# A four-layer gated decoder on one core: Gelu feed-forward without clamp and over-4 sum, a weight split moved, warm-up matmuls and some steps of attention moved ahead

### Which function is being tuned?

```python
def _L2_ffn_ref(x, w1, b1, w2, b2):
    MANT_BITS = 8
    _PWL_X = jnp.linspace(-4.0, 4.0, 33, dtype=jnp.float32)
    _PWL_Y = 0.5 * _PWL_X * (1.0 + jax.lax.erf(_PWL_X / jnp.sqrt(jnp.float32(2.0))))
    def float2fix(x, mantissa_bits):
        s = jnp.float32(2.0 ** mantissa_bits)
        q = jnp.round(x * s) / s
        return x + jax.lax.stop_gradient(q - x)
    def pwlin_gelu_basic(x, mantissa_bits_in, mantissa_bits_out):
        xq = float2fix(x, mantissa_bits_in)
        y = jnp.interp(xq, _PWL_X, _PWL_Y)
        y = jnp.where(xq > 4.0, xq, jnp.where(xq < -4.0, jnp.float32(0.0), y))
        return float2fix(y, mantissa_bits_out)
    h = jnp.einsum('bsd,df->bsf', x, w1) + b1
    h = float2fix(h, MANT_BITS)
    h = pwlin_gelu_basic(h, MANT_BITS, MANT_BITS)
    h = float2fix(h, MANT_BITS)
    out = jnp.einsum('bsf,fd->bsd', h, w2) + b2
    return float2fix(out, MANT_BITS)
...
x = x + jnp.tanh(g_xattn[0]) * _L0_xattn_ref(ctx_1024, ctx_1024, _layernorm(x, axis=-1), ...)
x = x + jnp.tanh(g_ffn[0]) * _L0_ffn_ref(_layernorm(x, axis=-1), ...)
... (the same for layers 1, 2 and 3)
```

### Which lines change?

- Feed-forward of layer 2: the clamp to +-1024 before the grid is dropped, the grid goes on beyond +-4 with Gelu itself, and the over-4 part (a relu, a rounding step, a sum) goes with it. The scaling by 256 moves into the rounding, which is two linked ScalarE steps now. The norm of sequence 1 comes after tile 1 instead of tile 0.
- `weights0_rest` (low part of the weights of feed-forward 0) moves from gather 3 to the head of layer 0.
- `keep_warm(6, 0)` before the query spreading of each attention, `keep_warm(4, 2)` after the third score tile of attention 1.
- In attention 2, the first pair of transposed scores of sequence 1 and their two exponentials come before the matmuls of the overwritten keys.
- The down products of feed-forwards 0, 1 and 3 do the low part of the input last and wait for it only there.
- In feed-forward 3, sequence 1, the router's exponential comes after two relus instead of before them.

```diff
+            def product_low_last(out, w_rest, w, r, r_rest, rest_ready, start=True, stop=True):
+
+                E.matmul(out, high(w_rest), high(r), start=start, stop=False)
+                E.matmul(out, w, high(r), start=False, stop=False)
+                pe.wait_ge(*rest_ready)
+                return E.matmul(out, w, r_rest, start=False, stop=stop)
...
                 last.then_inc(nT_done.sem, 1)
+                if (a, b) == (2, 1):
+                    pe.wait_ge(*nT_ready.after(a, b))
+                    scores_T(a, b, 0)
...
                     project_q(a, 0)
+                keep_warm(6, 0)
                 for g in range(G):
                     spread_q(a, 0, g)
                 for u in range(NT * G):
                     scores(a, 0, u)
                     if u == 2:
+                        if a == 1:
+                            keep_warm(4, 2)
                         norm_center(s, 1)
...
                 for n in range(0, H, 2):
-                    scores_T(a, 1, n // 2)
+                    if (a, n) != (2, 0):
+                        scores_T(a, 1, n // 2)
...
                 def down(j):                                  # ffn0
-                    pe.wait_ge(*lo_done(lo0_v, lo0_p, b, j))
+                    pe.wait_ge(*(hg_ready.after(b, j - 1) if j else gelu0.after(b, 0)))
...
-                    last = product(PSQ[6], F0("down")[:, j * 128:(j + 1) * 128], f0_hi[:, c], src, h_lo[:, j % 4, :],
-                                   start=j == 0, stop=j == 8)
+                    last = product_low_last(PSQ[6], F0("down")[:, j * 128:(j + 1) * 128], f0_hi[:, c], src, h_lo[:, j % 4, :],
+                                            lo_done(lo0_v, lo0_p, b, j), start=j == 0, stop=j == 8)
...
                 def down(n):                                  # ffn1, and ffn3 in the same way
-                    pe.wait_ge(*lo_done(lo1_v, lo1_p, b, n))
+                    pe.wait_ge(*hh_ready.after(b, n))
...
                 if (a, b) == (2, 1):                          # ScalarE
                     inverse_sums(2, 0)
+                    probabilities(2, 1, 0)
+                    probabilities(2, 1, 1)
                     act.wait_ge(*o_norm.after(2, 0))
...
                     act.wait_ge(*sum_ready.after(b, j))
+                    link(A.activation(hq(b, j), hq(b, j), ACT.Copy, scale=256.0, bias=MAGIC))
                     A.activation(hq(b, j), hq(b, j), ACT.Copy, bias=-MAGIC).then_inc(h2_ready.sem, 1)
...
-                    link(A.activation(hq(b, j), hq(b, j), ACT.Relu, bias=refl[:, 3:4]))
-                    A.activation(hq(b, j), hq(b, j), ACT.Copy, bias=MAGIC).then_inc(over_ready.sem, 1)
-                    if m == 1:
-                        norm_rstd(5, 1)
                     if m == 7:
                         norm_rstd(6, 0)
                     if m:
                         rounded(m - 1)
+                    if m == 1:
+                        norm_rstd(5, 1)
...
             def ffn3(b):                                      # ScalarE
-                if b:
-                    router(2, b)
                 for n in range(32):
+                    if b and n == 2:
+                        router(2, b)
...
                 positions(1, 1)                               # VectorE, layer 0
+                weights0_rest()
                 one_hots(0)
                 for n in range(U):
                     weighted(n)
-                    if n == 3:
-                        weights0_rest()
...
-                n, t = hq(b, j), qt(j)
+                n = hq(b, j)
                 link(V.tensor_scalar(n, n, MAGIC, -MAGIC, ALU.add, ALU.add))
-                link(V.tensor_scalar(t, n, -1024.0, 1024.0, ALU.max, ALU.min))
                 if m >= 4:
                     dve.wait_ge(*gelu2.after(0, m - 4))
-                link(V.tensor_scalar(floored(j), t, -31.5, MAGIC64, ALU.add, ALU.add))
-                V.scalar_tensor_tensor(qt(j), floored(j), MAGIC64, t, ALU.subtract, ALU.subtract
+                link(V.tensor_scalar(floored(j), n, -31.5, MAGIC64, ALU.add, ALU.add))
+                V.scalar_tensor_tensor(qt(j), floored(j), MAGIC64, n, ALU.subtract, ALU.subtract
                                        ).then_inc(q2_ready.sem, 1)
...
-                link(V.scalar_tensor_tensor(d, d, -1.0 / 64, y01(j, 0), ALU.mult, ALU.add))
-                dve.wait_ge(*over_ready.after(b, j))
-                V.scalar_tensor_tensor(hq(b, j), d, 256.0, hq(b, j), ALU.mult, ALU.add).then_inc(sum_ready.sem, 1)
+                V.scalar_tensor_tensor(hq(b, j), d, -1.0 / 64, y01(j, 0), ALU.mult, ALU.add).then_inc(sum_ready.sem, 1)
...
-                    if m == 0:
+                    if m == 1:
                         norm_scale(5, 1)
...
-                    if b and n < 3:
-                        router(2, b, 6, ((1,), (2, 3), (4,))[n])
+                    if b and 1 <= n < 4:
+                        router(2, b, 6, ((1,), (2, 3), (4,))[n - 1])
```

More of the change, by code:

```diff
@@ L418, in bass_flamingo_gated_layers_kernel @@
         b2_ready = signal("b2_ready", 1)
-        over_ready = signal("over_ready", B, 4)
         sum_ready = signal("sum_ready", B, 4)
@@ L1169, in down @@
                     e = n // 2
-                    pe.wait_ge(*lo_done(lo1_v, lo1_p, b, n))
+                    pe.wait_ge(*hh_ready.after(b, n))
                     if n % 2 == 0 and e >= 2:
                         pe.wait_ge(*yg_ready.after(0, b, e - 2))
-                    product(PSQ[4 + e % 2], F1("w2")[:, n * 128:(n + 1) * 128],
-                            f1_hi[:, 4096 + n * 128:4096 + (n + 1) * 128], hid2[:, n % 4, :], h_lo[:, n % 4, :],
-                            start=n % 2 == 0, stop=n % 2 == 1).then_inc(dn1_done.sem, 1)
+                    product_low_last(PSQ[4 + e % 2], F1("w2")[:, n * 128:(n + 1) * 128],
+                                     f1_hi[:, 4096 + n * 128:4096 + (n + 1) * 128], hid2[:, n % 4, :], h_lo[:, n % 4, :],
+                                     lo_done(lo1_v, lo1_p, b, n), start=n % 2 == 0, stop=n % 2 == 1
+                                     ).then_inc(dn1_done.sem, 1)
                 for n in range(16):
@@ L1254, in down @@
                     e, j = n // 4, n % 4
-                    pe.wait_ge(*lo3.after(b, n))
+                    pe.wait_ge(*relu3.after(b, n))
                     if j == 0 and e >= 2:
@@ L1259, in down @@
                         pe.wait_ge(*yg_ready.after(1, 0, 6 + e))
-                    product(PSQ[4 + e % 2], F3B("w2")[:, n * 128:(n + 1) * 128],
-                            f3_hi[:, 4096 + n * 128:4096 + (n + 1) * 128], hid2[:, n % 4, :], h_lo[:, n % 4, :],
-                            start=j == 0, stop=j == 3).then_inc(dn3_done.sem, 1)
+                    product_low_last(PSQ[4 + e % 2], F3B("w2")[:, n * 128:(n + 1) * 128],
+                                     f3_hi[:, 4096 + n * 128:4096 + (n + 1) * 128], hid2[:, n % 4, :], h_lo[:, n % 4, :],
+                                     lo3.after(b, n), start=j == 0, stop=j == 3).then_inc(dn3_done.sem, 1)
                 if b == 0:
@@ L1528, in attention @@
                 for n in range(H):
-                    probabilities(a, 1, n)
+                    if a != 2 or n >= 2:
+                        probabilities(a, 1, n)
                     if n == 5:
@@ L1700, in _ @@
             P.memset(refl[:, 2:3], 0.25 - MAGIC64 / 256)
-            P.memset(refl[:, 3:4], -1024.0)
             P.memset(refl[:, 7:8], -1e-9)
```

### Where does the old version spend its time?

How to read it: one execution, slowest core, us unless ns; L and a number is a source line. 1 busy time by engine, 2 the same in 40 slices (tenths; PEclk the granted TensorE clock), 3 DMA queues, 4 the chain that set the end, 5 groups by cost and what they waited for, 6 DMA issues and landing times.

```text
span 621.2 us, 7993 instructions
## 1 busy us (share of the span) xinstructions
PE 547.2 (88%) x2951; PEld 219.8 (35%) x2977; DVE 416.6 (67%) x793; ACT 299.7 (48%) x511; POOL 37.6 (6%) x56
## 2 busy tenths in 40 slices
PE   8979999898979999998996988873688899998996
PEld 3323344433334434333332323220243333343342
DVE  2883999869553556677776551689776467487667
ACT  3622333155635346434335545797544454653553
POOL 4000000023200000221221000000000000000000
PEclk9986999989899999998998899966799799999999
DMA  6694662057010000000000000000000000000000
GB/s 186 159 200 118 170 179 87 0 220 314 1 30 1 1 1 1 1 1 0 2 1 1 0 1 0 1 1 0 0 1 1 1 1 2 0 1 17 1 0 18
DMA packets 6201, 26.74 MB, mean 43 GB/s; under 512 B 1354, under 2 KB 2922, under 8 KB 4178
## 3 DMA queue, kind: packets, MB, share of 16 engines
q1 hardware_dynamic: 6162, 26.22, 14.4%
HBM read 25.53 MB, written 0.69 MB: 42 GB/s over the span
## 4 chain that ended last, share of the span: by engine, by line
PE 65%; DVE 19%; issue 6%; ACT 6%; DMA 2%; POOL 1%; DVEq 0%; POOLq 0%; ACTq 0%
PE ps L581 8%; PE ps L583 8%; PE ps L582 7%; PE ps L684 4%; PE ps L946 4%; PE ps L949 3%; PE ps L936 3%; PE ps L937 3%; PE ps L595 3%; DVE early L2076 3%; DMA work<-i_rows 2%; PE ps L881 2%; PE ps L605 2%; PE ps L1085 2%; PE ps L889 2%
## 5 line engine op out<-in xcount | busy, mean ns | idle before, releaser
L1759 DVE TENSOR_TENSOR work<-work 128x512 bf16<-128x512 f32 x96 | 66.2, 695 | 35.8 <-ACT work L1651 26.7
L1651 ACT ACTIVATE work<-ps,f_sb 128x512 f32<-128x512 f32 x64 | 43.3, 687 | 38.6 <-PE ps L583 38.6
L2076 DVE TENSOR_REDUCE early<-ps 128x4 f32<-128x308 f32 x96 | 40.7, 476 | 27.0 <-PE ps L889 17.3
L581 PE MATMUL ps<-xn,arena 128*128 128x512 bf16 x124 | 48.7, 393 | 1.6 <-DVE work L2340 1.2
L583 PE MATMUL ps<-xn,arena 128*128 128x512 bf16 x127 | 49.7, 391 | 0.1
L684 PE MATMUL ps<-work,early 78*32 78x512 bf16 x640 | 45.6, 405 | 4.5 <-DVE work L1856 4.1
L582 PE MATMUL ps<-xn_lo,arena 128*128 128x512 bf16 x127 | 48.6, 383 | 0.5 <-issue 0.3
L1482 ACT ACTIVATE work<-ps 77x512 f32<-77x512 f32 x64 | 34.6, 588 | 24.1 <-PE ps L937 24.0
L936 PE MATMUL ps<-work,early 128*77 128x512 bf16 x96 | 38.0, 396 | 2.9 <-ACT work L1468 2.7
L581 PE MATMUL ps<-work,arena 128*128 128x512 bf16 x93 | 36.5, 392 | 4.5 <-DVE work L1759 2.1
L1596 ACT ACTIVATE work<-ps 128x512 f32<-128x512 f32 x32 | 19.0, 597 | 41.8 <-PE ps L583 41.7
(11 more groups left out here) (344 smaller groups left out, 1036.2 us busy)
## 6 DMA issues: line engine op xcount, KB each, us to landing
work<-i_rows SPq DMA_DIRECT2D x20, 640.0 KB, 5.8
arena<-f3big SPq DMA_DIRECT2D x1, 4096.0 KB, 22.0
arena<-f SPq DMA_DIRECT2D x1, 3076.0 KB, 12.6
f_sb<-f SPq DMA_DIRECT2D x1, 1160.0 KB, 7.3
arena<-att SPq DMA_DIRECT2D x1, 772.5 KB, 7.5
early<-f SPq DMA_DIRECT2D x1, 514.5 KB, 12.7
x<-xT SPq DMA_DIRECT2D x2, 256.0 KB, 3.4
outT<-x SPq DMA_DIRECT2D x2, 256.0 KB, 2.0
```

The costliest lines, as they stand in the source:

```text
L581: E.matmul(out, w, high(r), start=start, stop=False)
L1651: A.activation(hid2[:, n % 4, :], PSQ[n % 4], ACT.Relu, bias=F3("b1")[:, n:n + 1]).then_inc(relu3.sem, 1)
L1759: ins = V.tensor_tensor(out, src, high(src), ALU.subtract)
L2076: V.tensor_reduce(nmx[:, b, t, HG * g:HG * g + HG], score_bank(b, u)[:, 0:HG * M].rearrange("p (h m) -> p h m", h=HG), AX.X, ALU.max, nega ...
```

### How fast was the old version?

| | before |
|---|---|
| median of 3 runs | 620.49 us (619.88 to 623.22) |
| the profiled execution | 623.06 us, span 621.2 us |
| granted TensorE clock, mean | 0.944 |
| PE busy | 547.2 us (88%) |
| DVE busy | 416.6 us (67%) |
| ACT busy | 299.7 us (48%) |
| POOL busy | 37.6 us (6%) |
| chain that ended last | PE 65%, DVE 19%, issue 6%, ACT 6%, DMA 2% |

### What was expected?

The prediction saw TensorE busy 547 of 621 us, but the change acting mostly where another engine or the clock sets the pace. Terms of -5, -5, -3 and -1.5 sum to -14.5 us, 606; predicted 606.5 us, range 598 to 614.

### Did it help?

Change in run time: -3.5%.

| | before | after |
|---|---|---|
| median | 621.86 us (4 runs) | 600.12 us (4 runs, 598.99 to 603.23) |
| the profiled execution | 623.06 us, span 621.2 | 599.21 us, span 597.3 |
| granted clock, mean | 0.944 | 0.981 |

The ratio is 0.9654 (95% interval 0.9594 to 0.9714): about 21.5 us faster, 17.8 to 25.2.

What follows compares the result with a forecast made beforehand.

Steps and rivals of the forecast that it cites:

- The wait in layer 0 and the clock behind it: Layer 0, TensorE's wait before a one-hot and the 13 us at clock 0.50 after it: 2 us plus 3, so -5.
- Halving it: Layer 0, the slow clock after the wait: counted as 3 us, for a clock that falls later or not.
- The shift at the head: Head of layer 0: one-hot 0 comes 2.1 us later, but behind warm-up matmuls, so it costs about 0.4 us.
- the walk along both queues: Gelu feed-forward of layer 2, queues followed tile by tile: the next normalised input comes about 5 us earlier, -5.
- The fear that the rounding chain would eat the gain: Gelu feed-forward, within the opposing case of 622 us: longer rounding eats what VectorE saves; same time was given 0.05.
- The waits in the attentions: Attentions: warm-up matmuls fill waits of 1.8 us before slow stretches of 9 and 7 us; with scores ahead, -3.
- The low part last and the later router: Ends of the feed-forwards: products that wait for the low part last, and the later router, save -1.5 us.

### Why was the prediction right in direction and range, and too small?

The forecast was 606.5 us (598 to 614), from terms that add up to 14.5 us less than before. The kernel took 600.12 us, a ratio of 0.9654 (0.9594 to 0.9714), 21.5 us less.

**The main cause.** TensorE spends less time at half clock (about 23 us in the profile of the changed kernel against 70 in that of before), and VectorE has less to do where it sets the pace. Two parts of the change carry most of it. The weights' subtraction moved out of a wait in layer 0: alone it took 7.0 us off (ratio 0.9888). The Gelu part with fewer steps: alone 6.5 us (0.9896). Both together, with nothing else, took 15.7 of the 21.5 us (0.9749, 0.9698 to 0.9800). The other 5.8 us are the difference of two times whose intervals overlap. The traces show 1 us of it at the start of the last feed-forward's second sequence and 0.2 to 0.5 us by the order of the products in feed-forward 0. That the rest is slow-clock stretches that have become rarer is argued from the mean clocks, and no run isolates it: 0.959 to 0.975 in the four executions with the two parts, 0.974 to 0.981 in the four of the whole change.

**The wait in layer 0 and the clock behind it: mechanism right, size too small.** In the kernel before, TensorE waited 2.35 us before gather 4 (the fifth of layer 0's 20 gathers), and its clock was 0.50 for the next 13 us. The prediction took 2 us for the wait and 3 us for the clock, as if that stretch might only move. In the traces layer 0 is 8.9 us shorter with the move alone and 9.0 with the whole change. The 13 us of TensorE work at 0.50 are 6.5 us at 1.00; with the wait of 2.35 us that makes 8.9. So the whole stretch was given back. The kernel with the subtraction left in its place and ten warm-up matmuls put before gather 4 shows it best: the gather even came 1.8 us later in the stage, what lies behind it was 6.6 us shorter, and the kernel took 0.9892 of the time, as much off as by the move, within the intervals. The clock, not the wait, is the larger part. Halving it was the step that failed most. The 9 us are not had in every execution either. In three profiles, one with the warm-ups in the wait and two with the move, part of a slow stretch came back in layer 0. In the two with the move it came behind a longer wait of the next gathers (1.67 and 1.20 us, against 0.80 in the changed kernel's profile), and layer 0 gained 6.5 and 7.0 us; with the warm-ups in the wait it gained 4.8.

**The shift at the head costs nothing much: right.** The first one-hot of layer 0 came 1.7 us later, since the subtraction now stands before it, but the first gather waited only 0.21 us for it behind the warm-up matmuls and started at 28.41 us instead of 28.50; 0.4 us had been allowed.

**The Gelu part: the walk along both queues was right, and so was its size.** The forecast was 5 us, read off the queues of VectorE and ScalarE. Timed alone, the part gave 6.5 us, with 3.5 to 9.5 in the interval. Six profiles with the new steps have this stretch 4.7 to 6.1 us shorter than the profile of before, but five with the old steps differ among themselves too, from -0.3 to +2.1 us, and the averages of the two groups are 6.5 us apart. The spread goes with the clock: in all profiles but one, the more of the stretch ran at 0.50, the longer it was than others with the same code. How much that is can be worked out from a window as its length times twice what its clock lacks to 1.00, and profiles with equally much of it can be paired. The first two lines are the new steps alone and a kernel with the old steps, about 24 us at 0.50 each; the last two are the whole change without its scores ahead and the old steps in the kernel before, about 27 us each:

```profile
375.48:442.43 66.95, 48.94 (x178) 17.87 (x179) 41.97 (x71) 44.69 (x74) 0.00 (x0) 0.82 0.00 0
382.03:453.95 71.92, 47.09 (x177) 17.37 (x179) 50.76 (x87) 49.57 (x82) 0.00 (x0) 0.83 0.00 0
...
368.20:435.74 67.54, 51.24 (x185) 18.68 (x186) 41.98 (x71) 44.67 (x74) 0.00 (x0) 0.80 0.00 1
380.02:452.25 72.23, 48.75 (x177) 17.70 (x179) 50.77 (x87) 49.71 (x82) 0.00 (x0) 0.81 0.00 0
```

At equal clock the new steps are 5.0 and 4.7 us shorter. What goes beyond that came together with less slow clock, in this stretch and in others; whether the new steps bring that about is not shown. VectorE is no longer the only limit; these are its waits in the later part of the stretch, before and after (the engine's line, whom it waited for, us in total, times, longest):

```profile
DVE y_tmp L2400 <- PE ps L1218: 2.9, 1, 2.9
DVE xn L1767 <- ACT rstd L1323: 1.9, 1, 1.9
DVE work L2391 <- ACT work L1623: 0.3, 1, 0.3
```

```profile
DVE work L2405 <- ACT work L1641: 4.0, 2, 2.0
DVE y_tmp L2412 <- PE ps L1232: 2.9, 1, 2.9
DVE xn L1782 <- ACT rstd L1337: 0.5, 1, 0.5
```

VectorE waited 0.3 us for ScalarE's Gelu before and waits 4.0 us now, twice 2.0 us at tiles 2 and 3. The 16 VectorE steps that went are 8.9 us of its busy time (8 of 0.43 and 8 of 0.69), and it stands idle for 24.3 us of the stretch instead of 21.5. Ahead of the first of the two waits ScalarE loads a table for 1.28 us; ahead of the second it makes four steps of about 0.7 us for the other sequence. The fear that the rounding chain would eat the gain did not come true.

**The waits in the attentions: the cause was read too firmly, and the size stays open.** The forecast was 3 us for the warm-up matmuls and the scores ahead; the two traces show 2.8 us in attention 1 and 2.45 in attention 2. The warm-ups do shorten the wait that they stand in (1.82 us before, 0.45 after, in attention 1). But the slow stretch of attention 2 was not behind such a wait: it followed one of 1.28 us much later in that attention, where only the scores ahead could act. And the slow stretch of attention 1 (9 us at 0.51 before) comes and goes without the warm-ups too: of nine profiles without them five ran that part 2.7 us shorter as well, four of those in kernels that have the code of before there. The two with warm-ups did not have it, and are only 0.06 us shorter than those five. In attention 2, with the scores where they were, two of seven were also 2.4 us shorter, and one in part; with them ahead, two of four were so and two in part. Timed, the change without warm-ups has a ratio of 0.9704 (0.9662 to 0.9746), without the scores ahead 0.9701 (0.9636 to 0.9767). Each costs about 3 us by the middle of its interval, and neither is clear of the 0.9654 of the whole. What each is worth by itself stays open.

**The low part last and the later router: 1.5 us forecast, and about that measured.** The last stretch, most of feed-forward 3 of sequence 1, is 1.01 to 1.07 us shorter in all four profiles that have both, and 0.26 us with the order of products alone, so some 0.8 us are left to the router's place. In feed-forward 0 the order is worth 0.2 to 0.5 us. The other 1.5 us of that stage in the traces of before and after are a clock dip at 154 to 158 us that is also missing in two kernels with the old order. With the new order alone the dip came at 130 to 140 us, and the kernel took 622.44 us beside a before of 622.39.

**The account.** Averages over the profiles with and without each part's code differ by 8.3 us in layer 0, 1.9 in feed-forward 0, 0.4 in attention 0, 1.2 in attention 1, 6.5 in the Gelu part, 1.0 in attention 2 and 1.05 at the end: 20.3 us against 21.5 timed. Of the 6.5 about 5 are the steps themselves, by the pairs above. The terms of attention and feed-forward 0 rest on two to nine profiles each and are not settled.

### What carries over to other kernels?

A wait of TensorE that is short against the stretch at half clock behind it has to be priced with the whole stretch: here 2.35 us of wait in layer 0 stood for 9 us. Whether the stretch is paced by TensorE is read from the other engines' busy time in it (TensorE 13 of 13 us, VectorE 3.5); then filling the wait with matmuls that nobody reads gave as much as removing it. And one profile before and one after are not enough to credit a slow stretch to an edit: look at the same stage in kernels in which its code is untouched, and compare profiles in which the stage spent equally long at half clock.

### What did the runs show of the hardware?

The slow stretches of the clock come and go in one and the same program. The kernel with the Gelu part alone ran at 611.0 and 611.2 us (mean clock 0.969) and four times at 618.0 to 618.3 us (0.951 to 0.954). Nine executions of the kernel before lay between 619.29 us at 0.957 and 626.08 us at 0.938. The same stage with the same instructions differed by 2.7 us (attention 1), 2.4 us (attention 2) and 4.7 us (feed-forward 0, from -1.5 to +3.2).

The Trainium skill, page "TensorE: Matmul & The Clock Gate", section on the HAM clock gate, says that the unit which judges TensorE's activity looks in windows that run freely and do not start with the kernel, so that it depends on the phase when the clock changes. That agrees with the runs here, where the clock fell behind a wait in one run and not in another: the wait of 1.6 us at the start of attention 1 was followed by a clock of 1.00 in the kernel with the moved subtraction alone and by 0.57 in the kernel with the Gelu part as well, in the same code of that stage. No run here shows the windows themselves. The same section of the Trainium skill says that the clock has two levels only, which agrees with stretches at 0.50 and 1.00 here; values between them, such as 0.66, are averages over a window of the profile that holds both.
